# Storing three output tiles as whole rows in one transfer each

## The edit

The two stores of a tile's y (chunks 0 to 2, chunks 3 and 4) become one store of all its columns for tiles 1, 2 and 4, at the place of the second one. It counts on the semaphore of the second part. The waits of the sigmoids that reuse the buffer are set to match: the sigmoid of chunk 0 of tiles 3, 4 and 6 now waits for the whole store, and the counts for the semaphore of the first part leave out the tiles that no longer use it. Everything else is as before.

```diff
--- before.py
+++ after.py
@@ -40,6 +40,7 @@
     SECOND = [slice(0, 1), slice(1, 3), slice(3, 5)]
     W_FIRST = 2
     ALONE = [0, TILES - 2]
+    WHOLE = [1, 2, 4]
 
 
 
@@ -193,8 +194,9 @@
                     tile_step(2 * i + e, e)
             for t in ALONE:
                 sp.wait_ge(first_stored[t], 16)
-            for each in stored:
-                sp.wait_ge(each, 16 * TILES // 2)
+            for n, each in enumerate(stored):
+                whole = [t for t in WHOLE if n == t % 2 * len(MOVES)]
+                sp.wait_ge(each, 16 * (TILES // 2 - len(whole)))
             for n in range(len(WIDE_TILES)):
                 sp.wait_ge(wide_stored[n], 16)
                 sp.wait_ge(rest_stored[n], 16)
@@ -249,8 +251,10 @@
                     act.wait_ge(probs_ready, probs_done(t, 0))
                     act.dma_start(y_tiles[t, :, cols], y_sb[:, parity, cols]).then_inc(first_stored[t], 16)
                 for k in range(len(MOVES)):
+                    if t in WHOLE and k == 0:
+                        continue
                     if c + 1 == move_stop(k):
-                        cols = move_cols(k)
+                        cols = slice(0, V) if t in WHOLE else move_cols(k)
                         if t in ALONE and cols.start == 0:
                             cols = slice(CHUNK, cols.stop)
                         if t in WIDE_TILES and cols.start == WIDE_COLS.start:
@@ -261,7 +265,13 @@
 
             def probs(t, parity, c, uses, logits=logit_ps):
                 if uses is not None and c in MOVES:
-                    act.wait_ge(stored[parity * len(MOVES) + MOVES.index(c)], 16 * uses)
+
+                    k = MOVES.index(c)
+                    ahead = [u for u in range(parity, t, 2) if not (k == 0 and u in WHOLE)]
+                    if ahead:
+                        act.wait_ge(stored[parity * len(MOVES) + k], 16 * len(ahead))
+                    if t - 2 in WHOLE and k == 0:
+                        act.wait_ge(stored[parity * len(MOVES) + 1], 16 * uses)
                     if t == 2 and c == 0:
                         act.wait_ge(first_stored[0], 16)
                     if t - 2 in WIDE_TILES and MOVES.index(c) == 1:
```

## What the kernel has to compute

```python
def _L0_rec_ref(x, w, b):
    h = jax.nn.sigmoid(x @ w + b)
    y_pred = jax.nn.sigmoid(h @ w.T)
    return y_pred
```

## The kernel as it stood

| | |
|---|---|
| median of 3 runs | 207.18 us (206.86 to 208.4) |
| profiled execution | 207.49 us, span 205.7 us |
| TensorE matmuls (PE) busy | 179.9 us, 87% |
| VectorE (DVE) busy | 107.1 us, 52% |
| ScalarE (ACT) busy | 80.9 us, 39% |
| moved by DMA | 85.00 MB, mean 413 GB/s |
| mean granted TensorE clock | 0.955 of full |

### Profiler output for the unedited kernel

How to read it: one execution, slowest core, us unless ns; L and a number is a source line. 1 busy time by engine, 2 the same in 40 slices (tenths; PEclk the granted TensorE clock), 3 DMA queues, 4 the chain that set the end, 5 groups by cost and what they waited for, 6 DMA issues and landing times.

```text
span 205.7 us, 5503 instructions
## 1 busy us (share of the span) xinstructions
PE 179.9 (87%) x2272; PEld 129.9 (63%) x2272; DVE 107.1 (52%) x177; ACT 80.9 (39%) x91; POOL 7.2 (3%) x20
## 2 busy tenths in 40 slices
PE   7884999999999999999999999799996999968200
PEld 6764877677776777767777767577766776712000
DVE  0796996446665556654566545466643564400000
ACT  3000003354533465334553445525333433469800
POOL 5000000000000000000001300000003000000000
PEclk9999999999999999999999999999997999988855
DMA  6999999999999999999999999999999999998896
GB/s 221 421 405 433 438 432 449 380 438 435 418 431 445 420 454 408 421 442 447 420 419 436 430 421 434 410 374 452 435 428 417 418 411 423 387 427 379 363 423 287
DMA packets 6688, 85.00 MB, mean 413 GB/s; under 512 B 920, under 2 KB 920, under 8 KB 1944
## 3 DMA queue, kind: packets, MB, share of 16 engines
q1 hardware_dynamic: 3568, 43.10, 49.8%
q10 hardware_dynamic: 2600, 39.73, 45.5%
q0 software_dynamic: 512, 2.06, 2.8%
HBM read 43.10 MB, written 41.79 MB: 413 GB/s over the span
## 4 chain that ended last, share of the span: by engine, by line
PE 59%; DMA 24%; ACT 5%; issue 3%; DVE 2%; SPq 1%; ACTq 0%; DVEq 0%
PE work_ps L403 29%; DMA x_sb<-in_r_x_dram 24%; PE logit_ps L428 14%; PE work_ps L410 13%; ACT y_sb L277 4%; PE work_ps L418 1%; DVE turned L332 1%; PE work_ps L428 1%; SPq L172 1%; DVE w_cols L342 1%; SPq L184 0%; SPq L183 0%; SPq L181 0%; ACT h_sb L290 0%; DVE quarters L338 0%
## 5 line engine op out<-in xcount | busy, mean ns | idle before, releaser
L332 DVE COPY turned<-work_ps 128x512 f32<-128x512 f32 x160 | 99.5, 683 | 69.2 <-PE work_ps L403 69.0
L403 PEld LDWEIGHTS work_ps<-ident,x_sb 128*128 128x128 f32 x640 | 79.6, 196 | 33.3 <-issue 28.1
L403 PE MATMUL work_ps<-ident,x_sb 128*128 128x128 f32 x640 | 90.6, 291 | 7.2 <-DMA x_sb<-in_r_x_dram 7.0
L277 ACT ACTIVATE y_sb<-logit_ps 128x1024 f32<-128x1024 f32 x74 | 71.7, 1022 | 63.7 <-PE logit_ps L428 63.7
L428 PE MATMUL logit_ps<-w_cols,h_sb 32*128 32x512 f32 x296 | 43.1, 652 | 1.9 <-ACT y_sb L277 1.9
L410 PE MATMUL work_ps<-turned,w_sb 128*32 128x128 f32 x1280 | 43.2, 276 | 0.0
L410 PEld LDWEIGHTS work_ps<-turned,w_sb 128*32 128x32 f32 x1280 | 32.5, 109 | 5.6 <-issue 1.1
L290 ACT ACTIVATE h_sb<-work_ps,bias 128x128 f32<-128x128 f32 x8 | 2.9, 368 | 47.2 <-PE work_ps L418 47.2
L428 PEld LDWEIGHTS logit_ps<-w_cols,h_sb 32*128 32x128 f32 x296 | 11.8, 186 | 11.1 <-issue 6.7
L219 POOL DMA_DIRECT2D out_dram<-y_sb x4 | 2.7, 671 | 149.7 <-ACT y_sb L277 149.7
L418 PEld LDWEIGHTS work_ps<-quarters,same_d 128*128 128x128 f32 x16 | 2.4, 188 | 6.0 <-DVE quarters L338 5.2
(11 more groups left out here) (14 smaller groups left out, 2.3 us busy)
## 6 DMA issues: line engine op xcount, KB each, us to landing
x_sb<-in_r_x_dram SPq DMA_DIRECT2D x6, 3072.0 KB, 26.6
out_dram<-y_sb ACTq DMA_DIRECT2D x6, 3072.0 KB, 23.1
x_sb<-in_r_x_dram SPq DMA_DIRECT2D x7, 2029.0 KB, 26.8
out_dram<-y_sb ACTq DMA_DIRECT2D x6, 2029.0 KB, 20.0
x_sb<-in_r_x_dram SPq DMA_DIRECT2D x5, 1024.0 KB, 9.8
out_dram<-y_sb ACTq DMA_DIRECT2D x4, 1024.0 KB, 13.4
out_dram<-y_sb ACTq DMA_DIRECT2D x2, 2048.0 KB, 12.0
x_sb<-in_r_x_dram SPq DMA_DIRECT2D x1, 2048.0 KB, 22.3
```

Of the source, the lines that this page charges most:

```text
L277: nc.scalar.activation(cols[:, e * per:(e + 1) * per, :], logits[:, e * per * BANK:(e + 1) * per * BANK].rearrange("p (g v) -> p g v", v=B ...
L332: nc.vector.tensor_copy(turned[:, slot, :], bank[:, :]).then_inc(round_copied, 1)
L403: ins = nc.tensor.transpose(bank[:, j * P:(j + 1) * P], blocks[:, m, :], ident[:, :])
```

## A guess before measuring

The prediction took DMA transfers to set the pace: 85.00 MB at 431 GB/s, 197 us of 205.7 us. Waiting 1 to 2 us less for x, minus about 1 us given back, left 0.7 us less: 206.5 us, range 203.5 to 210.0 us.

## Timing with the edit

The kernel now needs 2.2% more time.

The kernel became slower: 211.21 us (median of 5 runs, 210.68 to 213.77) against 207.18 us, a ratio of 1.022 with a 95% interval of 1.018 to 1.026. Timed once more on another chip it gave 1.028 (1.022 to 1.034). The profiled execution took 211.09 us, with a span of 209.3 us. One kernel further down needs a caution: two of the five runs of the one with half-row packets were slow ones (214.29 us, the profiled one, and 211.58 us), so its ratio is that of the other three (208.34 to 209.3 us), and of its trace only shares of the queues are used.

The account below looks back on a forecast made before the run.

Parts of the forecast that it names:

- The way to the other side: Whole stores land late; both buffer stalls, some 4 us each, delay TensorE and next loads; about half of 8 us remains: 211 us.
- slower by over 1%: Outcome given chance 0.23, beside 0.46 for within 1% and 0.31 for faster by over 1%.
- x lands earlier and part of the 7.0 us of waiting can go: With y held back from 67.15 to 76.10 us, x's queue has less beside it; 1 to 2 us less waiting.
- 5.22 MB at half of 431 GB/s need 24 us, so a stall of 3 to 4 us, and again for tile 4: At tile 3's first chunk, written 21.5 us after tile 1's store is issued, ScalarE may stall; likewise at tile 4.
- This should mostly be absorbed, since TensorE later waits for x anyway: ScalarE's stalls at tiles 3 and 4 mostly vanish behind a full DMA queue; stalls and later y give back about 1 us.
- The DMA engines were not expected to run dry: At 67 us an estimated 5.5 MB is outstanding, about 13 us of work, against 9 us of holding back.
- The bytes of y come back later: Delayed y falls at the run's end, where the last 26 us at DMA share 0.87 leave at most 3.4 us slack.

## Review

### Why the prediction was wrong

The prediction was 206.5 us, a small gain, with 203.5 to 210.0 us as the range; measured were 211.21 us, outside it. The way to the other side that it named, 211 us through stalls on the buffer of which half reach the end, gives the measured time and is what the trace of the changed kernel shows. But the outcome that it belongs to, slower by over 1%, had only 23%, and it holds only one of two causes.

**The main cause: a whole store holds the next tiles up in two ways at the same place, and each of them, with the late hand-over, is enough for nearly the whole loss.** It frees the output buffer only with its last byte, and its packets are whole rows of 40.8 KB, which take the DMA engines from x. The ratios to the kernel before, with their intervals, where tiles 1, 2 and 4 are handed over late:

| | packets of at most 24.6 KB | packets of 40.8 KB |
|---|---|---|
| the next tile in the buffer waits for the last byte | 1.018 (1.012 to 1.023), two stores each, chunks 3 and 4 first | 1.022 (1.018 to 1.026), again 1.028 (1.022 to 1.034), the changed kernel |
| it doesn't | 1.007 (1.001 to 1.013), two stores each, in order; 1.010 (1.006 to 1.013), one store with halved rows and no wait | 1.029 (1.022 to 1.037), one store, no wait |

**The packets.** Between 104 and 118 us, while tile 2's store ran beside x, y's share of the engines rose from 50.2 to 65.0%, and x moved 2.07 MB instead of 2.93 MB. With the buffer waits taken away but the whole rows kept, y had 66.6%, a transfer of x landed after 38.6 us instead of 32.8 us, TensorE waited 6.9 us for it where it had been 1.1 us, and the kernel was as slow as the changed one. Cutting the rows of that same kernel into two packets, with nothing else changed, brought y's share to 50.4% and the ratio from 1.029 to 1.010. For tile 4 alone, where ScalarE waited no longer than usual, one whole store cost 1.9% and two stores at the same late place cost 0.3%. The Trainium skill ("DMA: Bandwidth & Descriptors", section "Queues, rings and completion order") says that a DMA engine goes round the queues that have work and takes a whole packet from each. The packet counts of the two queues in that stretch agree with it before (179 and 178), after (96 and 96) and with halved rows (148 and 146); with two late stores in reverse they were 185 and 146, so one for one does not hold everywhere.

**The wait on the buffer.** The changed kernel's trace shows it: the first chunk of tile 4 began at 127.61 us instead of 119.10 us, held by the store. Two late stores with the packets of before, in the order that makes the first chunk wait for the last byte, lost 1.8%; in the other order 0.7%. The two causes don't add: while ScalarE holds TensorE, x catches up (that transfer landed after 31.6 us in the changed kernel), and when ScalarE doesn't, TensorE meets the missing x instead. That is why the trace of the changed kernel blames the store, and removing that wait gives nothing back.

**Step by step.**

- "x lands earlier and part of the 7.0 us of waiting can go": x did land earlier, 22.6 us instead of 27.7 us after its issue at 78 us. But the 7.0 us were not late in the run, as the prediction said: 3.9 us of them stand in the first 18 us. The 3.0 us that are late went to nothing, beside new waits of 1.3 and 6.2 us behind ScalarE. The prediction took the order of the bytes into account and not the size of the packets.
- "5.22 MB at half of 431 GB/s need 24 us, so a stall of 3 to 4 us, and again for tile 4": by its own numbers, 24 us less 21.5 us, the stall would be 2.5 us. The stores landed after 23.8 and 27.35 us. ScalarE's idle times were 4.36 and 9.20 us with 2.0 us usual, and the starts moved by 2.3 and 8.5 us. The second was mis-sized by a factor of two: its store was itself issued 2.3 us later, at 99.87 us, and took 3.6 us more.
- "This should mostly be absorbed, since TensorE later waits for x anyway", with about 1 us given back: this step failed most. ScalarE held TensorE for 1.3 + 6.2 = 7.5 us, and TensorE had only 3.0 us of late waiting for x to set against it, of which it gave all. 4.5 us were left by this sum, against 3.9 us at the last store and 3.6 us at the span's end. And behind the hold stood the second one, the late x, which the sum had at nothing.
- The DMA engines were not expected to run dry. From 60 to 100 us they didn't (429 GB/s against 431), but later they moved less: in the stretch from 120 to 140 us the bytes moved fell from 409 to 375 GB/s.
- "The bytes of y come back later": handing over later costs something by itself, 0.7% for three tiles in two stores each. Its trace shows a wait of 6.4 us for tile 3's store that stood behind tile 2's late one.

**What stays open.** The parts are not additive, so the 2.2% can't be split into shares of packets and wait. The changed kernel with its waits kept and its packets halved was not tried; the nearest to it, two late stores in reverse, has 1.018, and its interval overlaps that of the changed kernel, so that smaller packets alone help is shown for tile 4 only. Tiles 1 and 2 whole gave 1.0%, and without their waits a spread too wide to judge.

### What to carry to other kernels

Where loads and stores fill the DMA engines together, the bytes of a packet decide which queue gets ahead: merging stores into longer rows can starve the loads that the compute waits for, though the engines spend no less time on the stores. A merged transfer also moves a buffer's release to its last byte, so compare its landing time with the time to reuse before merging. A wait that the trace names may only stand in front of another one of the same length; take it away once before calling it the cause. And before counting on waits to absorb a delay, look where they fall: a total over the run does not say.

### What the runs showed of the hardware that was not expected

- Whole-row packets brought no throughput: y's queue took 94.8 us of the engines against 93.6 us before, for the same 39.73 MB and 2168 packets instead of 2600.
- The share between two busy queues followed the packets: between 104 and 118 us y had 50.2% with its rows in two parts, 50.4% with half rows, and 65.0 to 66.6% with whole rows. Just behind a late hand-over, from 80 to 92 us, it had 57.5% with half rows and 58.8% with two late stores in order, but 50.9% where the late stores went in reverse.
- Behind a stall TensorE ran at a lower clock: in the 20 us with TensorE's 6.2 us wait the granted clock was 0.83 (partly at the lower of the two levels, 1.2 and 2.4 GHz), and the first 16 transposes behind it took 2.62 us where most others take 2.2 to 2.3 us. In the kernel without waits the 16 behind the 6.9 us wait took 3.68 us. The length of the wait does not tell the cost: in the kernel before, the 16 behind a wait of 1.97 us took 3.63 us, and those behind one of 1.08 us took 2.29 us.
